# Queries and keys in three bf16 parts, each head on one half of TensorE's rows

### What does this kernel compute?

```python
Q = split_heads(x @ qw, HEADS)
K = split_heads(x @ kw, HEADS)
V = split_heads(x @ vw, HEADS)
score = jnp.einsum('bhqd,bhkd->bhqk', Q, K) / jnp.sqrt(jnp.float32(d))
...
score = score - NEG * (1.0 - causal)
weights = jax.nn.softmax(score, axis=-1)
attn = jnp.einsum('bhqk,bhkd->bhqd', weights, V)
return merge_heads(attn) @ ow
```

### Which lines change?

Queries and keys are split into three bf16 parts, and six products of parts stand as 48 rows. Each head lies on one half of the 128 partitions, heads 0 and 2 from partition 0, heads 1 and 3 from partition 64, in query and key stacks alike; rows that hold zeros for other heads are gone. The negative maximum is split by GpSimd into two bf16 parts, which are two more rows. In a slot the score and the shifted product are on opposite halves, the shifted products come in twelve units instead of eleven and in another order, and from step 1 on they belong to the slots of their own step. The last two parts of queries and keys are computed by GpSimd, for the first batch by ScalarE and VectorE. The stacks of step 0 go through DRAM as all others, and the code that made them on the chip is gone. The score tile of 128 columns is no longer computed as 256.

```diff
-SHIFTED = [(j, (r,)) for j in (0, 1) for r in range(R)] + [(2, (0, 1)), (2, (2, 3)), (3, (0, 1, 2, 3))]
+PARTS = ((0, 2), (0, 1), (0, 0), (1, 0), (2, 0), (1, 1))
+
+
+def products_of(side, part):
+
+    at = [c for c, pair in enumerate(PARTS) if pair[side] == part]
+    return len(at), slice(at[0], at[-1] + 1, at[-1] - at[-2] if len(at) > 1 else 1)
+
+
+SCORE_ROWS = len(PARTS) * HD
+MAX_PARTS = 2
+half, place = lambda r: r % 2, lambda r: r // 2
+rows_of = lambda r, count: slice(HALF * half(r), HALF * half(r) + count)
+PT_ORDER = [half(r) * (R // 2) + place(r) for r in range(R)]
+
+SHIFTED = [(0, (1,)), (0, (3,)), (1, (1,)), (0, (0,)), (0, (2,)), (1, (0,)),
+           (1, (3,)), (2, (1, 3)), (3, (1, 3)), (1, (2,)), (2, (0, 2)), (3, (0, 2))]
...
-LAST_UNIT = {3: 0, 7: 1, 9: 2, 10: 3}
...
+LAST_UNIT = {4: 0, 9: 1, 10: 2, 11: 3}
...
-AHEAD = 3
...
         if slot == 3 and valid(n + 1):
+            events.append(("max_split", n + 1, None))
+        if slot == 4 and valid(n + 1):
             events.append(("max_transpose", n + 1, None))
         if valid(n + 2):
             events.append(("scores", n + 2, slot))
-        ahead_n, unit = divmod(NSC * n + slot + AHEAD, NSC)
-        if valid(ahead_n) and unit < NSH:
-            events.append(("shifted", ahead_n, unit))
+        if n in (-1, 0):
+            of, unit = divmod(NSC * n + slot + FIRST_AHEAD, NSC)
+            if of == 0:
+                events.append(("shifted", of, unit))
+        elif valid(n):
+            events.append(("shifted", n, slot))
         if valid(n - 1) and slot in PV_SLOT:
             events.append(("pv", n - 1, PV_SLOT[slot]))
...
-        q_planes = nc.dram_tensor("q_planes", (2, HEADS, 3, HD, SEQ), F32, kind="Internal").ap()
-        k_planes = nc.dram_tensor("k_planes", (2, HEADS, 4, HD, SEQ), F32, kind="Internal").ap()
+        q_planes = nc.dram_tensor("q_planes", (2, HEADS, HD, len(PARTS), SEQ), BF16, kind="Internal").ap()
+        k_planes = nc.dram_tensor("k_planes", (2, HEADS, HD, len(PARTS), SEQ), BF16, kind="Internal").ap()
...
-        qk_f = work[:, 0:2]
-        q_hi, q_lo, k_hi, k_lo = (work[:, i].bitcast(F32R) for i in range(2, 6))
-        q_stack = sb("q_stack", [P, GROUPS, R, SEQ], F32R)
-        k_stack = sb("k_stack", [P, GROUPS, SEQ], F32R)
+        qk_rest = sb("qk_rest", [P, 2, SEQ])
+        parts = sb("parts", [P, 2, 3, SEQ], BF16)
+        q_stack = sb("q_stack", [P, GROUPS, R // 2, SEQ], BF16)
+        k_stack = sb("k_stack", [P, GROUPS, R // 2, SEQ], BF16)
...
-        neg_max = sb("neg_max", [R * TILES, 2, P], F32R)
+        max_parts = sb("max_parts", [P, 2, 2, MAX_PARTS, R // 2 * TILES], BF16)
+        neg_max = sb("neg_max", [MAX_PARTS * R * TILES, 2, P], BF16)
...
             def load_stacks(n):
 
                 b, g = divmod(n, GROUPS)
                 if n >= 2:
                     sp.wait_ge(scores_ready, NSC * (n - 2) + 1)
-                if n < GROUPS:
-                    sp.wait_ge(stacks_cleared, n + 1)
-                    sp.wait_ge(planes_set, 16 * 2)
-                if g == 0 or n == 1:
-                    sp.wait_ge(q_written, 16 * 3 * (b + 1))
+                if n == 0:
+                    sp.wait_ge(ones_ready, 1)
                 if n >= GROUPS:
                     sp.wait_ge(shifted_ready, NSH * (n - GROUPS + 1))
-                for r in range(R):
-                    sp.dma_start(q_stack[32 * r:32 * r + 3 * HD, g, r].bitcast(F32),
-                                 q_planes[b % 2][R * g + r].rearrange("c i t -> (c i) t"))\
-                        .then_inc(stack_loaded[n % 2], 16)
-                if g == 0 or n == 1:
-                    sp.wait_ge(k_written, 16 * 3 * (b + 1))
-                sp.dma_start(k_stack[:, g].bitcast(F32),
-                             k_planes[b % 2][R * g:R * g + R].rearrange("r c i t -> (r c i) t"))\
-                    .then_inc(stack_loaded[n % 2], 16)
+                for stack, planes, written in ((q_stack, q_planes, q_written), (k_stack, k_planes, k_written)):
+                    if g == 0:
+                        sp.wait_ge(written, 16 * 3 * (b + 1))
+                    for h in range(2):
+                        sp.dma_start(stack[HALF * h:HALF * h + SCORE_ROWS, g],
+                                     planes[b % 2][R * g + h:R * g + R:2].rearrange("i d c t -> (d c) i t"))\
+                            .then_inc(stack_loaded[n % 2], 16)
...
                     sp.wait_ge(shared_drained, drained(stage, n))
-                    sp.dma_start(q_stack[3 * HD:3 * HD + 1, n % GROUPS].bitcast(F32),
-                                 neg_max[:, n % 2].bitcast(F32)).then_inc(max_loaded[n % 2], 16)
+                    for h in range(2):
+                        first = HALF * h + SCORE_ROWS
+                        sp.dma_start(q_stack[first:first + MAX_PARTS, n % GROUPS],
+                                     neg_max[h * R * TILES:(h + 1) * R * TILES, n % 2]).then_inc(max_loaded[n % 2], 16)
...
-                    q_dst = q_planes[par].rearrange("h c i t -> c h (i t)")
-                    k_dst = k_planes[par].rearrange("h c i t -> c h (i t)")
-                    for ready, dst, hi, lo, hi_at, lo_at, lo_count, written in (
-                            (q_hi_ready, q_dst, q_hi, q_lo, (0, 1), (2,), 2 * b + 1, q_written),
-                            (k_hi_ready, k_dst, k_hi, k_lo, (0, 2), (1,), 2 * b + 2, k_written)):
-                        sp.wait_ge(ready, b + 1)
-                        for c in hi_at:
-                            sp.dma_start(dst[c], hi[:, :].bitcast(F32)).then_inc(written, 16)
-                        sp.wait_ge(qk_lo_ready, lo_count)
-                        for c in lo_at:
-                            sp.dma_start(dst[c], lo[:, :].bitcast(F32)).then_inc(written, 16)
+                        for loaded in stack_loaded:
+                            sp.wait_ge(loaded, 16 * 4 * 2 * (b - 1))
+                    for part in range(3):
+                        for side, planes, written in ((0, q_planes, q_written), (1, k_planes, k_written)):
+                            count, at = products_of(side, part)
+                            sp.wait_ge(part_ready[part], 2 * b + side + 1)
+                            sp.dma_start(planes[par].rearrange("h i c t -> (h i) c t")[:, at],
+                                         parts[:, side, part].unsqueeze(1).to_broadcast([P, count, SEQ]))\
...
                     unit = NSC * n + i
-                    if i == 0 and n:
-                        pe.wait_ge(stack_loaded[n % 2], 16 * (R + 1) * ((n + 1) // 2))
-                    elif i == 0:
-                        pe.wait_ge(first_ready, 2)
+                    if i == 0:
+                        pe.wait_ge(stack_loaded[n % 2], 16 * 4 * (n // 2 + 1))
                     if unit >= RING:
                         pe.wait_ge(max_done, maxima(unit - RING + 1))
                     for at, t in enumerate(tiles):
-                        width = max(P * (t + 1), 2 * P)
+                        width, rows = P * (t + 1), rows_of(r, SCORE_ROWS)
                         last = nc.tensor.matmul(ps_scores[:, unit % RING, 2 * P * at:2 * P * at + width],
-                                                q_stack[:, n % GROUPS, r, t * P:(t + 1) * P],
-                                                k_stack[:, n % GROUPS, 0:width], start=True, stop=True,
+                                                q_stack[rows, n % GROUPS, place(r), t * P:(t + 1) * P],
+                                                k_stack[rows, n % GROUPS, place(r), 0:width], start=True, stop=True,
                                                 skip_group_check=True)
                     last.then_inc(scores_ready, 1)
                 elif stage == "max_transpose":
                     shared(stage, n)
-                    pe.wait_ge(max_done, NMAX * (n + 1))
-                    nc.tensor.transpose(ps_shared[0:R * TILES, 0:P], row_max[:, n % 2], ident[:, :])\
-                        .then_inc(shared_filled, 1)
+                    if n == 0:
+                        pe.wait_ge(ident_ready, 2)
+                    pe.wait_ge(max_split, MAX_PARTS * (n + 1))
...
+                    nc.tensor.matmul(ps_shared[0:MAX_PARTS * R * TILES, 0:P],
+                                     max_parts[:, n % 2].rearrange("p h c i -> p (h c i)"), ident_half[:, :],
+                                     start=True, stop=True, skip_group_check=True).then_inc(shared_filled, 1)
                 elif stage == "shifted":
                     j, heads = SHIFTED[i]
                     unit = NSH * n + i
                     if i == 0:
-                        pe.wait_ge(max_loaded[n % 2], 16 * (n // 2 + 1))
+                        pe.wait_ge(max_loaded[n % 2], 16 * 2 * (n // 2 + 1))
                     if unit >= RING:
                         pe.wait_ge(exp_done, unit + 1 - RING)
-                    nc.tensor.matmul(ps_shifted[:, unit % RING, 0:len(heads) * PT_WIDTH[j]],
```

(144 more changed lines are left out.)

23 lines of the change are left out of this document (5 added, 18 removed).

### What does the profiler show before the change?

How to read it: one execution, slowest core, us unless ns; L and a number is a source line. 1 busy time by engine, 2 the same in 40 slices (tenths; PEclk the granted TensorE clock), 3 DMA queues, 4 the chain that set the end, 5 groups by cost and what they waited for, 6 DMA issues and landing times.

```text
span 322.1 us, 6833 instructions
## 1 busy us (share of the span) xinstructions
PE 274.7 (85%) x1901; PEld 191.8 (60%) x1901; DVE 242.3 (75%) x957; ACT 198.1 (62%) x423; POOL 144.8 (45%) x189
## 2 busy tenths in 40 slices
PE   5659989999999989999959998987699899999700
PEld 5236655565556544556525554476599789999600
DVE  4799987877988984788996675677877566766416
ACT  2500976777766675666634777743468568888624
POOL 5940313324124466133466234673677445665710
PEclk9756999999999998999997999999689999999955
DMA  5562174321841144621021005244365866663154
GB/s 113 181 202 72 32 229 120 94 65 31 259 119 36 62 119 131 191 58 52 21 80 36 1 0 137 82 125 131 89 191 149 256 197 185 196 194 110 34 195 195
DMA packets 31300, 38.41 MB, mean 119 GB/s; under 512 B 6100, under 2 KB 17014, under 8 KB 31264
## 3 DMA queue, kind: packets, MB, share of 16 engines
q1 hardware_dynamic: 28992, 33.77, 35.8%
q0 software_dynamic: 2272, 4.22, 3.9%
HBM read 25.23 MB, written 13.06 MB: 119 GB/s over the span
## 4 chain that ended last, share of the span: by engine, by line
PE 53%; DVE 20%; issue 7%; DMA 7%; POOL 5%; ACT 4%; SPq 2%; DVEq 1%; POOLq 0%; ACTq 0%
PE banks L555 11%; PE banks L676 9%; PE banks L585 8%; PE banks L572 7%; DVE scratch L937 7%; PE banks L687 7%; PE banks L613 2%; PE banks L595 2%; POOL q_stack L1225 2%; PE banks L606 1%; DMA k_planes<-work 1%; PE banks L629 1%; DMA x_rows<-zeros 1%; PE banks L635 1%; DMA p_t<-y_rows 1%
## 5 line engine op out<-in xcount | busy, mean ns | idle before, releaser
L937 DVE CUSTOM_DVE_ANT_0 scratch<-banks,causal 128x128 bf16<-128x128 f32 (+3 forms) x256 | 113.3, 485 | 15.0 <-PE banks L555 14.6
L760 ACT ACTIVATE p_t<-banks 128x512 f32<-128x512 f32 (+1 forms) x176 | 91.1, 560 | 42.6 <-PE banks L572 40.6
L555 PE MATMUL banks<-k_stack,q_stack 128*128 128x256 f32 (+2 forms) x256 | 87.7, 396 | 8.5 <-DVE k_stack L950 4.6
L1290 POOL TENSOR_SCALAR_AFFINE_SELECT p_t<-p_t 128x512 f32<-128x512 f32 x64 | 40.9, 646 | 100.2 <-ACT p_t L760 100.1
L555 PEld LDWEIGHTS banks<-k_stack,q_stack 128*128 128x128 f32 x256 | 47.0, 203 | 41.0 <-DVE row_max L937 23.4
L572 PE MATMUL banks<-q_stack,k_stack 128*128 128x512 f32 (+1 forms) x176 | 67.1, 388 | 0.5 <-ACT p_t L760 0.2
L676 PE MATMUL banks<-xt_s,w_s 128*128 128x128 f32 x312 | 44.1, 286 | 6.3 <-ACT xt_s L806 6.2
L585 PE MATMUL banks<-p_t,v_ones 128*32 128x128 f32 (+3 forms) x512 | 47.5, 447 | 1.0 <-issue 0.7
L676 PEld LDWEIGHTS banks<-xt_s,w_s 128*128 128x128 f32 x312 | 39.6, 199 | 8.4 <-ACT xt_s L806 8.3
L687 PE MATMUL banks<-w_s,a_s 128*128 x312 | 42.4, 281 | 0.9 <-ACT y_s L827 0.7
L1148 DVE TENSOR_TENSOR h_s<-banks,b_s 128x512 f32<-128x512 f32 x39 | 26.9, 690 | 21.4 <-PE banks L676 16.0
(11 more groups left out here) (155 smaller groups left out, 315.1 us busy)
## 6 DMA issues: line engine op xcount, KB each, us to landing
w_s<-W SPq DMA_DIRECT2D x47, 256.0 KB, 3.1
k_stack<-k_planes SPq DMA_DIRECT2D x15, 256.0 KB
q_planes<-work SPq DMA_DIRECT2D x12, 256.0 KB, 3.0
k_planes<-work SPq DMA_DIRECT2D x12, 256.0 KB, 3.2
q_stack<-q_planes SPq DMA_DIRECT2D x60, 48.0 KB
work<-x_rows SPq DMA_DIRECT2D x39, 64.5 KB, 2.9
p_t<-y_rows SPq DMA_DIRECT2D x4, 512.0 KB, 4.8
out<-xs SPq DMA_DIRECT2D x4, 256.0 KB, 2.0
```

The source lines that it names most:

```text
L555: last = nc.tensor.matmul(ps_scores[:, unit % RING, 2 * P * at:2 * P * at + width], q_stack[:, n % GROUPS, r, t * P:(t + 1) * P], k_stack[ ...
L760: nc.scalar.activation(p_t[:, n % 2, at:at + size], ps_shifted[:, unit % RING, 0:size], ACT.Exp, scale=SCALE).then_inc(exp_done, 1)
L937: nc.vector.tensor_tensor_reduce(out=scratch[:, count % 4, 0:width], in0=ps_scores[:, unit % RING, 2 * P * at:2 * P * at + width], in1=cau ...
L1290: nc.gpsimd.affine_select(out=diag, in_=diag, compare_op=ALU.is_ge, fill=0.0, base=0, pattern=[[0, R], [1, P]], channel_multiplier=-1)\
```

### How long did it take before?

| | before |
|---|---|
| time, median of 3 runs | 325.44 us (323.74 to 325.56) |
| profiled execution: time | 323.84 us |
| profiled execution: span | 322.1 us |
| TensorE matmul busy | 274.7 us (85%) |
| TensorE weight load busy | 191.8 us (60%) |
| VectorE busy | 242.3 us (75%) |
| ScalarE busy | 198.1 us (62%) |
| GpSimd busy | 144.8 us (45%) |
| chain that ended last, by engine | PE 53%, DVE 20%, issue 7%, DMA 7%, POOL 5%, ACT 4% |

### What was predicted before the run?

The prediction took TensorE to bound the attention, with VectorE taking over after the change: 325.4 - 15 (gain) + 3.5 (later start) + 3.5 (GpSimd stalls) = about 317 us, 8 times in 10 between 304 and 329 us.

### What happened to the run time?

Slower: a run takes 16.0% more time than it did.

The change made the kernel slower: 377.02 us (median of 4 runs, 376.76 to 377.32) against 325.27 us for the kernel before on the same chip, a ratio of 1.160 (95% interval 1.156 to 1.164).

A forecast was written before the change was run, and what follows sets the result against it.

The forecast's parts named there:

- Stalls on GpSimd, 3.5 us: Attention: GpSimd now stands before each step's maxima and each later batch's queries and keys; 3.5 us charged for stalls.
- The strongest way to the other side: GpSimd busy with token spread, split of maxima late, TensorE stands: about 332 us; slower by over 1% given 0.20.
- 15 us of gain, with VectorE as the new limit: Attention: overlap frees TensorE, VectorE then limits; 75 us become 67.5 us, so roughly 150 us give 15 us.
- the 92% of the forecast: Attention: VectorE's busy share, 83% before, assumed to rise to about 92% once it is the limit.
- Products on opposite halves overlap: Attention: score and shifted product on opposite row halves run together; full overlap frees up to 2.5 us a step.
- The later start, +3.5 us: First scores: stacks through DRAM, write up to 4.22 us and a load, less a 4.64 us VectorE wait; about +3.5 us.

### Why was the prediction wrong?

The forecast was 317 us with a gain; the kernel took 377.02 us, against 325.27 us. Two of its terms failed: 3.5 us for stalls on GpSimd, and a gain of 15 us that counted on TensorE's full clock.

**The main cause** is the place of the causal masks in GpSimd's queue; the second is TensorE's clock. A step, four heads of one batch, has twelve slots. The change moved the shifted products from step 1 on three slots later, so that the masks of units 9, 10 and 11 came into slots 9 to 11, behind the token spread in slot 8, the eight indirect transfers by which GpSimd writes a batch's tokens to the rows of their experts; before, all masks of a step had come by slot 7. The transfers hold GpSimd some 10 us, P times V waits for the mask, and TensorE, which takes its queue in order, waits with it: 25.1 us in three places, where the kernel before had no such wait. With the transfers alone placed between the masks and behind the split of the maxima the kernel took 356.57 us, about 19 us less (a ratio to before of 1.102 instead of 1.160). The second cause: with products 48 or 50 rows high TensorE stayed at 1.2 GHz for long stretches of the attention. With the products alone put back to all 128 rows, zeros in one half and nothing side by side, it took 360.14 us, and with both edits 338.33 us.

**Stalls on GpSimd, 3.5 us: the step that failed first.** It counted what the change adds to GpSimd's queue (the split of the maxima and the parts), not what it moves there. The split cost TensorE 6.2 us of waits, the moved masks 25.1 us. The strongest way to the other side had the right engine and the right transfers, but let the split wait for them, at 332 us; it was the masks. When the transfers were spread one to a slot, the split was indeed hit: its wait rose from 6.2 to 15.1 us.

**15 us of gain, with VectorE as the new limit: failed for want of the clock.** The forecast took 0.23 us for 512 columns, from rows at full clock, and never asked whether the clock would stay. From 50 to 75 us TensorE was busy 23.80 of 25 us and VectorE 15.53: TensorE was the limit still, at half its clock, and what the pairing freed the clock took back. That is not for lack of work: with all products one behind the other on the same half, TensorE was busy 25.00 of 25 us and stayed at 1.2 GHz, at 440.68 us. Nor is it the idle time before the first scores: with sixty products put there, the clock was full when the scores began, fell to half during them, and the time was 377.79 us. With products of all 128 rows it rose to full soon after 40 us. The twelve of the sixteen steps that do not follow a token spread then took 125.6 us, against 135.2 us with half height and 124.2 us in the kernel before: full height lost the pairing and still won.

Where the clock was full, the gain came, though smaller. With the transfers alone moved, steps 2 to 5 ran at full clock on the same instructions as in the changed kernel and took 38.2 us; the changed kernel, at 1.2 GHz for the first 17 us of them, took 43.7 us, and the kernel before 40.3 us. That is 0.5 us a step over the kernel before, where 15 us in 16 steps are 0.9. VectorE was busy 7.15 and 7.07 of 8 us there, 89 and 88%, near the 92% of the forecast. Why the same products kept the clock in one execution and not in another stays open.

**Products on opposite halves overlap: right.** A score and a shifted product began together at 134.40 us, and the next two 0.17 and 0.23 us later. At full clock the same four steps took 41.2 us with full height and nothing side by side, 3 us more than paired. At 1.2 GHz the second step took 14.62 us with all products on one half, against 11.93 us paired. The Trainium skill, "TensorEngine Tiling (Array Packing)", section "Theoretical Speedup", gives up to 2x for a dimension of at most 64; the trace agrees that such products overlap, and the time of the whole kernel did not follow.

**The later start, +3.5 us: too small.** The first scores began at 24.79 us, 5.6 us later than at 19.23 us, after a wait of 9.12 us for the loaded stacks. By the end of the first step it was 12.8 us, of which full height gives back 5.2 us (58.20 against 63.43 us). The rest, 7.6 us, was not taken apart: the first stacks now made through DRAM are in it, and so is the clock, which with full height too stood at 1.2 GHz up to 40 us.

### What carries over to other kernels?

When a change shifts work in time, follow it on every engine's queue, not only on the one that it relieves: three slots put the masks behind 10 us of transfers that had always been there. A rate read from a trace holds for the clock at which it was read; before a product is made smaller, look at the granted clock and ask what the engine did while it was full. Here half-height products overlapped as planned, but ran at half the clock for long stretches, and over the whole attention that took more than the overlap gave.

### What did the runs show of the hardware?

Products 48 or 50 rows high in bf16, without a pause, left TensorE at 1.2 GHz: busy 25.00 of 25 us, 0.43 us for a product of 512 columns in place of 0.23 us. The same plan with 128 rows, zeros in one half, ran at 2.4 GHz over most of the attention. Half height does not always cost the clock: with the transfers alone moved, the same products ran at 2.4 GHz from about 62 to 102 us, with TensorE busy 7.28 and 7.15 of 8 us (P times V of 512 columns in 1.06 us). Why the height matters, and what decides between the two, was not measured.

The clock row can be wrong. In three runs, that with the products on one half and the two with the transfers of the spread moved, it read 1.00 in stretches where durations show half the clock: 1.93 us for a P times V that takes 0.99 to 1.06 us at full clock, and 2.00 us for a projection that takes 1.02 us. The Trainium skill, "TensorE: Matmul & The Clock Gate", section "Seeing it yourself", says that such clock events have been observed to be unreliable; the traces here agree, and the durations of one and the same product decided.

An indirect transfer keeps GpSimd's queue for about 1.26 us, start to start, eight of them for 10.1 us (133.18 to 143.26 us).
